# Attention's VectorE program written out per batch, projections as one run of 16 pieces, feed-forward down products one tile later

### What is the reference?

```python
def _L0_attn_ref(hidden_states, Wqkv, bqkv, Wout, bout):
    qkv = hidden_states @ Wqkv + bqkv
    ...
    q_l = q.reshape(b, h, m, l, dh).mean(axis=3)
    k_l = k.reshape(b, h, m, l, dh).mean(axis=3)
    attn1 = jax.nn.softmax(sim1, axis=-1)
    attn2 = jax.nn.softmax(sim2, axis=-1)
    attn3 = jax.nn.softmax(sim3, axis=-1)
    attn2_inv = _moore_penrose_pinv(attn2, PINV_ITERS)
    out = attn1 @ (attn2_inv @ (attn3 @ v))
    ...
def _L0_ffn_ref(x, w_gate, w_up, w_down):
    gate = fp4_linear(x, w_gate)
    y = fp4_linear(x, w_up)
    h = jax.nn.silu(gate) * y
    return fp4_linear(h, w_down)      # fp4_linear quantises both operands
def _L1_attn_ref(...):
    x_norm = _layernorm(x, ln_in_g, ln_in_b)
    xc = ...                          # depthwise convolution over time, 3 taps
    x_norm = x_norm + xc
    gate_all = x_norm @ gate_w.T + gate_b
    gate, input_gate = (gate_all[..., :H], gate_all[..., H:])
    gate = jax.nn.sigmoid(gate)
    Bm = x_norm * jax.nn.sigmoid(input_gate) @ B_w.T + B_b
    Cm = x_norm @ C_w.T + C_b
    ...                               # recurrence over time, then ssm @ D_w.T + D_b, times gate
x = x + _L0_attn_ref(_layernorm(x), ...)
x = x + _L0_ffn_ref(_layernorm(x), ...)
x = x + _L1_attn_ref(_layernorm(x), ...)
x = x + _L1_ffn_ref(_layernorm(x), ...)
```

### What was edited?

In attention VectorE's hardware loop over batches becomes four copies of its body; the first two groups of the next batch are normalised in the last steps of a batch, and TensorE and ScalarE no longer wait for the batch's end at its start (TensorE does before its first value product). The projections lose their loop of two rounds and run as 16 pieces; ScalarE takes C and B of a piece before the gates of the next, and TensorE does the B product before the projections of its step. In the feed-forward the down product and the update come a tile later, and TensorE and ScalarE take the turned `x` first.

```diff
@@ -339,7 +339,7 @@
 
             @block.vector
             def _(dve):
-                with dve.Fori(0, B) as b:
+                for b in range(B):
                     c = Chain(dve, s["dve"], b * CHAIN)
                     links = [0]
 
@@ -347,15 +347,12 @@
                         links[0] += 1
                         c.link(ins)
 
-                    dve.wait_ge(s["batch"], b + 1)
-
-
-                    def normalise(g):
+                    def normalise(g, b=b):
                         need(dve, s["tx"], b, 4, g - 1)
                         for j in range(4):
                             i = b * BATCH_TILES + 4 * g + j
-                            ins = dve.tensor_scalar(xn[:, g % 2, j, :], sh.x[:, i, :], sh.rstd[:, bass.ds(i, 1)],
-                                                    sh.shift[:, bass.ds(i, 1)], ALU.mult, ALU.add)
+                            ins = dve.tensor_scalar(xn[:, g % 2, j, :], sh.x[:, i, :], sh.rstd[:, i:i + 1],
+                                                    sh.shift[:, i:i + 1], ALU.mult, ALU.add)
                         ins.then_inc(s["xn"], 1)
 
                     def take_v(g):
@@ -374,8 +371,10 @@
                                                    t[:, :, g * 512:(g + 1) * 512].rearrange("p k (m l) -> p k m l", l=PER_MARK),
                                                    X_AXIS, ALU.add))
 
-                    normalise(0)
-                    normalise(1)
+                    if b == 0:
+                        dve.wait_ge(s["batch"], 1)
+                        normalise(0)
+                        normalise(1)
                     for g in range(4):
                         if g < 2:
                             normalise(g + 2)
@@ -531,13 +530,14 @@
                             weigh(step - 3)
                         if step >= 4:
                             update(step - 4)
+                        if b + 1 < B and 0 <= step - BATCH_TILES < 2:
+                            normalise(step - BATCH_TILES, b + 1)
                     assert links[0] == CHAIN, links[0]
 
             @block.scalar
             def _(act):
                 act.preload_act_table_set("natural_log_exp_and_others")
                 with act.Fori(0, B) as b:
-                    act.wait_ge(s["batch"], b + 1)
 
                     def copy_xnT(g):
                         need(act, s["tx"], b, 4, g + 1)
@@ -644,7 +644,6 @@
             @block.tensor
             def _(pe):
                 with pe.Fori(0, B) as b:
-                    pe.wait_ge(s["batch"], b + 1)
 
 
                     def turn(g):
@@ -678,6 +677,8 @@
                         if g < 3:
                             turn(g + 1)
                         queries_keys(g)
+                        if g == 0:
+                            pe.wait_ge(s["batch"], b + 1)
                         if g < 2:
                             values(g)
                     values(2)
@@ -1081,7 +1082,7 @@
                     act.copy(hqT[0:FF - full, slot, full:full + P],
                              ps_h[0:FF - full, 1, full - 512:full - 512 + P]).then_inc(s["hqt"], 1)
 
-                run_rounds(act, TILES, [(0, silu), (2, copy_hqT), (-1, copy_xqT), (-10, normalise)], XS)
+                run_rounds(act, TILES, [(0, silu), (-1, copy_xqT), (2, copy_hqT), (-10, normalise)], XS)
 
             @block.gpsimd
             def _(pool):
@@ -1170,7 +1171,7 @@
                     dve.wait_ge(s["xu"], i + 1)
                     dve.bn_stats(sh.stats[:, i, :], sh.x[:, i, :])
 
-                run_rounds(dve, TILES, [(0, hidden), (2, update), (-3, round_x), (-4, step_x), (-5, divide_x),
+                run_rounds(dve, TILES, [(0, hidden), (3, update), (-3, round_x), (-4, step_x), (-5, divide_x),
                                         (-6, largest_x)], XS)
 
             @block.tensor
@@ -1214,7 +1215,7 @@
                                         start=(k == 0), stop=(k == KF - 1))
                     ins.then_inc(s["d"], 1)
 
-                run_rounds(pe, TILES, [(0, gate_up), (2, turn_h), (-1, turn_x), (2, down)], XS)
+                run_rounds(pe, TILES, [(0, gate_up), (-1, turn_x), (3, down), (2, turn_h)], XS)
 
 
 STATE = 64
@@ projections
         STEPS = 2 * GROUPS
+        LANES = B * GROUPS
-            def at(eng, sem, h, count, per=STEPS):
-                if count > 0:
-                    eng.wait_ge(sem, h * per + count)
+            def lanes_of(u):
+
+                half = u // GROUPS % 2
+                return u // (2 * GROUPS), slice(64 * half, 64 * half + 64), slice(u % GROUPS * GROUP, (u % GROUPS + 1) * GROUP)
...
-                for step in range(min(lags), STEPS + max(lags)):
+                for step in range(min(lags), LANES + max(lags)):
                     for lag, emit in stages:
-                        if 0 <= step - lag < STEPS:
+                        if 0 <= step - lag < LANES:
                             emit(step - lag)
...
                 def _(pool):
-                    with pool.Fori(0, 2) as h:
-                        for u in range(STEPS):
+                    for u in range(LANES):
...
                 def _(dve):
-                    CHAIN = 4 * STEPS
-                    with dve.Fori(0, 2) as h:
-                        c = Chain(dve, s["dve"], h * CHAIN)
-                        dve.wait_ge(s["round"], h + 1)
+                    c = Chain(dve, s["dve"])
+                    dve.wait_ge(s["round"], 1)
...
                     steps_of([(0, normalise), (1, convolve), (2, gate_input), (2, add_gate_bias)])
...
                 def _(act):
-                    with act.Fori(0, 2) as h:
-                        act.wait_ge(s["round"], h + 1)
+                    act.wait_ge(s["round"], 1)
...
+                    def take_bc(u):
+                        h, q, span = lanes_of(u)
+                        at_least(act, s["cps"], u + 1)
+                        act.activation(ct[q, h, span], ps[q, 6, :], ACT.Identity, bias=st_cols[q, 3:4]).then_inc(s["ct"], 1)
+                        at_least(act, s["bps"], u + 1)
+                        act.activation(zb[q, h, span], ps[q, 7, :], ACT.Identity, bias=b_bias[q, 0:1]).then_inc(s["bz"], 1)
...
-                            if u == STEPS - 1:
-                                at(act, s["bz"], h, STEPS)
-                                at(act, s["gout"], h, 16 * STEPS, 16 * STEPS)
-                                at(act, s["gd"], h, STEPS)
-                                act.sem_inc(s["round"], 1)
...
-                        steps_of([(0, take_x), (2, gates), (3, take_bc)])
+                    steps_of([(0, take_x), (3, take_bc), (2, gates)])
...
                 def _(pe):
-                    with pe.Fori(0, 2) as h:
-                        pe.wait_ge(s["round"], h + 1)
+                    pe.wait_ge(s["round"], 1)
...
-                        steps_of([(0, turn), (2, project), (3, project_b)])
+                    steps_of([(0, turn), (3, project_b), (2, project)])
```

More of the change, by code:

```diff
@@ L1247, in ssm_stage @@
         mz0 z0 zr0 sq0 v0 lg0 r0 n0 mz1 z1 zr1 sq1 v1 lg1 r1 n1 init flagp flag fix dvs
-        y dd go xs gd xd turn_xd state""" + " " + " ".join(f"gl{i}" for i in range(4)))
+        y dd go xs gd xd state""" + " " + " ".join(f"gl{i}" for i in range(4)))
     with ExitStack() as ctx:
@@ L1461, in _ @@
                     pool.memset(xc[:, :, N + 1:N + 2], 0.0).then_inc(s["round"], 1)
-                    pool.sem_inc(s["turn_xd"], 1)
-                    with pool.Fori(0, 2) as h:
-                        for u in range(STEPS):
[L1466 to L1477, removed]
+                    for u in range(LANES):
+                        first = u // GROUPS * BATCH_TILES + 4 * (u % GROUPS)
+                        at_least(pool, s["xd"], u - 1)
+                        pool.wait_ge(s["gg"], u + 1)
+                        pool.tensor_tensor(gated_bias[:, u % 2, :, :], gate[:, u % 2, :, :], d_row[:, None, :].broadcast_to((P, 4, D)),
+                                           ALU.mult).then_inc(s["gd"], 1)
+                        pool.wait_ge(s["gd"], u + 1)
+                        x_ = sh.x[:, first:first + 4, :]
+                        pool.tensor_tensor(x_, x_, gated_bias[:, u % 2, :, :], ALU.add).then_inc(s["xd"], 1)
                 @block.sync
                 def _(sp):
-                    for u in range(2 * STEPS):
+                    for u in range(LANES):
                         sp.wait_ge(s["gg"], u + 1)
@@ L1485, in _ @@
                         sp.dma_start(gate_scratch[:, 4 * u:4 * u + 4, :], gate[:, u % 2, :, :]).then_inc(s["gout"], 16)
-                    sp.wait_ge(s["gout"], 2 * 16 * STEPS)
+                    sp.wait_ge(s["gout"], 16 * LANES)
                 @block.vector
                 def _(dve):
-                    CHAIN = 4 * STEPS
-                    with dve.Fori(0, 2) as h:
-                        c = Chain(dve, s["dve"], h * CHAIN)
-                        dve.wait_ge(s["round"], h + 1)
```

(153 more changed lines are left out.)

### What did one profiled run look like?

How to read it: one execution, slowest core, us unless ns; L and a number is a source line. 1 busy time by engine, 2 the same in 40 slices (tenths; PEclk the granted TensorE clock), 3 DMA queues, 4 the chain that set the end, 5 groups by cost and what they waited for, 6 DMA issues and landing times. The chain is left out here.

```text
span 3276.3 us, 53762 instructions
## 1 busy us (share of the span) xinstructions
PE 2735.1 (83%) x17834; PEld 1850.1 (56%) x17835; DVE 1747.2 (53%) x3054; ACT 1038.0 (32%) x2452; POOL 794.6 (24%) x814
## 2 busy tenths in 40 slices
PE   4888988988874999999957777777299999999994
PEld 2665675665663666666634345755166666666663
DVE  5565474474478888888746453347422222222244
ACT  2353453453452222222213235642022222222221
POOL 1001001001004555555402232232376000000066
PEclk9899898998986999999969796558699999999997
DMA  3000000000015100000000000015143211111155
GB/s 120 2 2 2 2 2 2 2 3 1 2 28 205 44 0 0 0 0 0 1 16 35 23 38 7 0 56 204 63 153 121 65 46 46 46 46 46 48 171 161
DMA packets 92565, 147.98 MB, mean 45 GB/s; under 512 B 12712, under 2 KB 71976, under 8 KB 92200
## 3 DMA queue, kind: packets, MB, share of 16 engines
q1 hardware_dynamic: 79816, 110.22, 10.4%
q0 software_dynamic: 12560, 35.27, 3.3%
HBM read 71.42 MB, written 74.03 MB: 44 GB/s over the span
## 5 line engine op out<-in xcount | busy, mean ns | idle before, releaser
L2264 PE MATMUL moe_ps<-moe_w,moe_xT 128*128 x1192 | 539.0, 595 | 4.2 <-ACT moe_xT L2295 4.2
L2316 DVE TENSOR_TENSOR moe_y<-moe_sg,moe_ps 128x512 f32<-128x512 f32 x149 | 102.5, 688 | 605.8 <-PE moe_ps L2264 499.0
L2264 PEld LDWEIGHTS moe_ps<-moe_w,moe_xT 128*128 128x128 f32 x1192 | 223.9, 191 | 232.1 <-issue 222.7
L1192 PE MATMUL ffn_ps_gu<-ffn_w_gu_T,ffn_xqT 128*128 128x352 f32 x1024 | 323.1, 469 | 5.0 <-DVE ffn_h L1157 4.5
L2281 PE MATMUL moe_ps<-moe_w,moe_yT 128*128 x1192 | 282.0, 380 | 0.0
L2151 POOL DMA_INDIRECT moe_ya<-rows_out,moe_pos x128 | 122.8, 959 | 622.5 <-DMA rows_out<-moe_yo 569.1
L1192 PEld LDWEIGHTS ffn_ps_gu<-ffn_w_gu_T,ffn_xqT 128*128 128x128 f32 x1024 | 191.2, 192 | 122.0 <-issue 25.8
L1213 PE MATMUL ffn_ps_y<-ffn_w_d_T,ffn_hqT 128*128 128x256 f32 (+1 forms) x768 | 195.3, 396 | 51.2 <-ACT ffn_hqT L1081 49.9
L2281 PEld LDWEIGHTS moe_ps<-moe_w,moe_yT 128*128 128x128 f32 x1192 | 215.2, 191 | 23.0
L338 POOL TENSOR_TENSOR x<-x,att_bo 128x256 f32 x64 | 43.4, 712 | 687.6 <-DVE att_xn L357 687.6
L1071 ACT ACTIVATE ffn_sg<-ffn_ps_gu 128x704 f32<-128x704 f32 x64 | 48.6, 760 | 468.8 <-PE ffn_ps_gu L1192 468.8
(11 more groups left out here) (351 smaller groups left out, 5280.2 us busy)
## 6 DMA issues: line engine op xcount, KB each, us to landing
moe_xi<-rows_in SPq DMA_DIRECT2D x149, 133.0 KB, 2.1
rows_out<-moe_yo SPq DMA_DIRECT2D x149, 128.0 KB, 1.7
rows_in<-ffn_zeros SPq DMA_DIRECT2D x35, 532.0 KB, 7.0
x<-in_hidden SPq DMA_DIRECT2D x8, 1024.0 KB, 11.8
gate_scratch<-ssm_gate SPq DMA_DIRECT2D x16, 512.0 KB, 2.6
ssm_gin<-gate_scratch SPq DMA_DIRECT2D x16, 512.0 KB, 3.7
moe_w<-in_w1T SPq DMA_DIRECT2D x2, 4096.0 KB, 19.2
out<-x SPq DMA_DIRECT2D x14, 512.0 KB
```

What stands on the lines that cost most here:

```text
L1192: ins = pe.matmul(ps_gu[:, n, 0:FF_HALF], xqT[:, slot, k * P:(k + 1) * P], w_gu_T[:, k, n * FF_HALF:(n + 1) * FF_HALF], start=(k == 0), st ...
L2264: ins = pe.matmul(ps[:, 1 + 2 * slot + half, :], xT4[:, slot, k * P:(k + 1) * P], w1[:, k, bass.ds(expert * (2 * INTER) + half * INTER, IN ...
L2316: dve.tensor_tensor(y[:, slot, :], sg[:, slot, :], ps[:, 2 + 2 * slot, :], ALU.mult).then_inc(s["y"], 1)
```

### How long did it take before?

| Stretch, us | What runs | TensorE busy | VectorE busy | ScalarE busy | Granted clock |
|---|---|---|---|---|---|
| 1700 to 1826 | projections, most of the first round | 94.61 | 68.31 | 38.02 | 0.83 |
| 1826 to 1960 | projections, second round and the end of the first | 100.24 | 69.67 | 40.65 | 0.86 |
| 1990 to 2200 | recurrence | 160.81 | 80.83 | 118.61 | 0.51 |
| 2200 to 3276 | recurrence's end, mixture of experts | 942.98 | 383.42 | 253.53 | 0.94 |

### What happened to the run time?

Run time went down by 3.6%.

The changed kernel takes 3160.24 us (median, 3159.77 to 3161.6) against 3279.0 us before in the same comparison: ratio 0.9637, 95% interval 0.962 to 0.9654, or about 119 us less. The forecast was 3166 us. The span of the profiled execution fell from 3276.3 to 3158.0 us, 118.3 us.

| Stretch | Before, us | After, us | Difference |
|---|---|---|---|
| Attention, TensorE's first transposition to VectorE's last statistics | 924.6 | 925.1 | +0.5 |
| Feed-forward, first gate product to last statistics | 626.3 | 580.3 | -46.0 |
| Projections, first transposition to the recurrence's first product | 288.4 | 217.2 | -71.2 |
| From there to the end | 1286.3 | 1285.9 | -0.4 |
| All the rest | 150.7 | 149.5 | -1.2 |

The account below looks back on a forecast made before the run. Where the change acts, TensorE was taken to set the pace, stopping once per piece for another engine. Feed-forward 44, projections 55 and attention 20 us sum to 119 us, 3161 us, shaded to 3166 us; range 3125 to 3210 us.

Parts of the forecast that it names:

- Feed-forward, forecast 44 us: Feed-forward: the later down product takes the hidden tile's copy (48.0 us of waits) off TensorE's path; VectorE just follows; 44 us.
- Projections, forecast 55 us: Projections: sigmoid and C copy leave the path before the C product, and running through saves a drain and fill; 55 us together.
- The reordering: Projections: a 16.4 us piece takes 12.5 us if the half clock goes, 15 us if it stays; 62 or 22 us.
- the drain and fill between the two rounds: Projections: running through the middle saves most of one drain and fill, perhaps 10 us.
- Attention, forecast 20 us: Attention: TensorE's 6.01 us wait at batch starts counts 15 us, VectorE's register work 5 us.
- VectorE's register work: Attention: VectorE's register work goes with the change, counted at 5 us.
- The jump of TensorE's own loop: Attention: TensorE's jump back, hidden before the change, may come out at a batch's start; no size of its own.
- The strongest way to a slower kernel: Feed-forward and mixture: denser work brings the granted clock down to 0.86, about 175 us on top, 3335 us; slower 0.03.

### Why was the prediction right in its sum and wrong in one part?

The forecast was 119 us less by the sum, shaded to 3166 us; the kernel took 3160.2 us, 119 us less. That the sum came out is in part luck: attention, put at 20 us, brought about 3, and the projections, put at 55 us, brought 71.

The main cause is the order of the work. In the feed-forward TensorE no longer stops once per tile for ScalarE's copy of the hidden tile, and in the projections it no longer stops once per piece for a chain of VectorE's gate bias, ScalarE's sigmoid and ScalarE's copy of C. With the old stage lists of the projections put back the kernel took 3202.0 us, with the feed-forward put back 3203.7 us; together they account for 85 of the 119 us by the medians, and for 46.6 + 46.0 us by the stretches of the trace. Another 24.6 us of the projections' stretch come from running through without a break between two rounds.

**Feed-forward, forecast 44 us: right in its main step.** The step was that the down product, a tile later, no longer waits for the copied hidden tile (48.0 us in 61 waits), and that VectorE can just follow. The wait fell to 2.0 us. The stretch fell by 46.0 us, and putting this part back returned it to 626.3 us, as before. Two things that the forecast had not priced cancelled. TensorE's waits for VectorE's product of gate and up rose by 10.6 us, from 4.5 to 15.1 us, in the filling of the pipeline and in small waits along the run. And TensorE's busy time for the same products fell by 10.5 us, from 570.1 to 559.6 us, as they follow one another without stops; with this part put back it was 570.0 us again.

**Projections, forecast 55 us: mechanism right, size 16 us short.** The step was that the C product waited for gate bias, sigmoid and C copy, that only gate bias and normalisation would stay exposed, and that a piece would take 12.5 us if the half clock went with the wait. A piece takes 12.65 us. The wait that remains is 0.74 us, where 1.1 us had been forecast, because the C product, at 1.9 us with its tail, hides a little more than the 1.7 us assumed. With ScalarE's old order alone, TensorE waited 45.6 us in 15 waits before the C product and the kernel took 3211.0 us, so ScalarE's order decides.

The reordering had been put at 45 us, between 62 us with the clock and 22 us without, and measured 46.6 us. That fit is partly luck as well. The forecast had read a piece of 16.4 us from two neighbours, while the mean over 16 pieces with the old order is 15.4 us, as the half clock falls on some pieces more than on others. And its 15 us for a piece without the clock does not follow from its own numbers: 16.4 less 3.13 plus 1.1 is 14.4 us, which makes 32 us over 16 pieces and not 22.

The term that was mis-sized is the drain and fill between the two rounds, put at 10 us; running through is worth 24.6 us. The trace of before had most of it, in the last C product of the first round and the first of the second:

```profile
1835.15 3.68 PE L1611 MATMUL ssm_ps<-ssm_xf,ssm_c_w 128*64 128x512 f32 x4 [3.27 <-ACT ssm_ct L1566]
...
1870.01 1.93 PE L1611 MATMUL ssm_ps<-ssm_xf,ssm_c_w 128*64 128x512 f32 x4
```

They are 34.9 us apart, against 15.4 us for a mean piece, so 19.5 us. Most of the other 5 us lies within the rounds: the 14 steps from C product to C product there took 15.7 us on average, 0.3 us more than in one run of 16. Why was not tried.

**The clock in the projections.** The granted clock of the stretch rose from 0.85 to 0.96, and the same products took 194.4 us of TensorE instead of 215.7 us. Of the 71.2 us, 21.3 are this. The Trainium skill, "TensorE: Matmul & The Clock Gate", section "Why this matters for your kernels", advises against idle gaps between bursts of matmuls for this reason. The trace agrees: with waits of 3.13 to 4.47 us before 14 of the 16 C products, twelve of these products took 2.54 to 3.68 us and two took 1.93 us, and without the waits all 16 take 1.93 us.

**Attention, forecast 20 us: wrong.** The step was that the idle time before a batch (6.01 us) would go, less a loop jump of TensorE, and that VectorE's register work would count 5 us. Attention's part alone made the kernel 3.3 us faster (ratio 0.999, 0.9982 to 0.9999), and its stretch in the changed kernel was 925.1 us against 924.6 us. Two things failed. The jump of TensorE's own loop, which had been named but not priced, stands bare with 2.56 us once the rows are ready. And the forecast took saved idle time as saved time. The half clock came with the shorter gap too: the mean granted clock over the ten microseconds behind it fell from 0.69 to 0.55, with the full clock back between 280 and 282 us of the span in both. Over the whole stretch TensorE idled 8.9 us less and was busy 9.4 us longer with the same products. With TensorE's loop written out too, idle time and half clock at the start both went, and the kernel took 3137.6 us, 22.6 us less. That is about the size which had been forecast for attention; it needed a change that was not made. VectorE's register work showed no gain of its own: with the old start of the batch and VectorE's program written out the kernel took 3159.1 us, the same as the changed kernel. What writing it out did was to remove 3.55 us that VectorE idled before its first normalisation of the second batch, which took TensorE's gap from 6.01 to 3.18 us.

**The strongest way to a slower kernel** had been said to be a lower granted clock from denser work. The feed-forward kept 1.00 with TensorE busy 542.8 of 560 us, and the time from the recurrence on did not move (1286.3 and 1285.9 us). The lower clock did not come.

### What carries over to other kernels?

Where an engine copies results for TensorE and also does work that waits for TensorE's next product, put the copy first in its program; price the wait together with the slow clock behind it, and read the cost of a drain between rounds from product to product across the boundary. Shortening an idle gap of TensorE may give nothing until it is closed and the clock stays up, so find all that ends in the same gap (here rows, VectorE's loop and TensorE's loop) and remove it together. Look at the loop of the engine that the others wait for too, not only at that of the engine that it seems to wait for. TensorE's loop written out with VectorE's kept was not tried, so this case does not show what that loop is worth by itself.

### What did the runs show of the hardware that was not expected?

The turn of a hardware loop around a long body (TensorE's for one batch of attention) showed as idle time of TensorE that waits for nothing. It was 2.50 to 2.75 us at the three starts of the changed kernel, and 2.50 to 4.45 us over the profiled executions of all five kernels that share its attention program; it was gone when the loop was written out. The Trainium skill, "Advanced Engine Details and Errata", section "Control Flow Timing", gives about 108 ns for a compare-and-branch; the turn measured here is some 23 to 41 times that, and the measurement decides for a loop of this length. What else the turn does was not tried.

The same attention program took between 918.4 and 925.1 us in the profiled executions of these five kernels, and windows of the same 926 us have a granted clock of 0.91 or 0.92. Differences of a few microseconds between two profiles of such a stretch say nothing. The length did not grow with the idle time at the starts: the longest stretch, 925.1 us, had 7.8 us of it in all, and the shortest, 918.4 us, had 11.3 us.
